# Spreading attention columns through DRAM instead of through TensorE in a two-block graph attention kernel

### Which function is being tuned?

```python
h = jnp.maximum(_layernorm(x), 0.0)                       # 32 graphs, 256 nodes, 256 features
# layer 0
Wh = h @ W
s_i, s_j = Wh @ a1, Wh @ a2
e = leaky(s_i[:, :, None] + s_j[:, None, :])
attention = softmax(where(adj > 0, e, -9e15), axis=1)
x = x + leaky(attention @ Wh)
h = jnp.maximum(_layernorm(x), 0.0)
# layers 1 and 2: gat_layer with 4 heads (then elu), then with 1 head
xl = (h @ W).reshape(B, N, H, F)
asrc, adst = einsum(xl, a_src), einsum(xl, a_dst)         # the columns
e = leaky_relu(asrc[:, :, None, :] + adst[:, None, :, :])
attn = softmax(where(mask[..., None], e, NEG_INF), axis=1)
out = einsum('bsdh,bshf->bdhf', attn, xl)
x = x + h_of_layer_2
```

### Which lines change?

Source columns of layer 0 for graphs 1, 2, 3 and of layer 2 for graphs 0, 1, 2 no longer go through TensorE: they are stored in DRAM by SyncE as they lie in SBUF and loaded back broadcast. Layer 1's columns are stored as they lie too, without a transpose and a copy. In DRAM a column then has the order (p, t), and ScalarE reads it with a stride of two elements. The small products that picked the folded vectors out of `folded` become transposes, and the picking is done by VectorE. The order of the work on all engines and the banks are new; the new order is shown only where the text needs it.

```diff
+SPREAD_0, SPREAD_2 = (0,), (3,)
-TURNS_BY_VECTOR = {(0, 2), (0, 3), (1, 2), (2, 0), (3, 0)}
+TURNS_BY_VECTOR = {(0, 0), (1, 2), (2, 0), (2, 3)}
...
+        def natural(columns):
+            return columns.rearrange("q p t -> q t p")
+        def by_tile(row):
+            return row.rearrange("q (t p) -> q t p", p=P)
...
-        def rows_out(eng, g, b):
-            if g >= 2:
-                eng.wait_ge(columns_out[g - 2], 16)
-            eng.wait_ge(rows1_ps, count(g))
-            copy(eng, rows1[g % 2][:], bank[b][0:H * T, 0:P]).then_inc(rows1_ready, 1)
...
-            def spread_1(g):
-                sp.wait_ge(rows1_ready, count(g))
-                sp.dma_start(columns[g], rows1[g % 2][:]).then_inc(columns_out[g], 16)
-                sp.wait_ge(columns_out[g], 16)
+            def store_columns_0(g):
+                sp.wait_ge(cols0_ready, count(g, T))
+                sp.dma_start(columns[g, 0], cols0[g][:, 0, :]).then_inc(columns_out[0][g], 16)
+            def load_columns_0(g):
+                sp.wait_ge(columns_out[0][g], 16)
+                sp.dma_start(src0[g][:], columns[g, 0].unsqueeze(0).broadcast_to([P, P, T])).then_inc(src0_in[g], 16)
+            def store_columns_1(g):
+                sp.wait_ge(cols1_ready, count(g, T))
+                sp.dma_start(columns[g, 1:1 + H].rearrange("h p t -> p h t"), cols1[g][:, 0]).then_inc(columns_out[1][g], 16)
+            def load_columns_1(g):
                 if g >= 2:
                     sp.wait_ge(y1_ready, count(g - 2, H * T))
-                sp.dma_start(src1[g % 2][:].rearrange("q h n -> q (h n)"), columns[g].rearrange("r p -> (r p)").unsqueeze(0)
-                             .broadcast_to([P, H * T * P])).then_inc(src1_in[g], 16)
+                sp.wait_ge(columns_out[1][g], 16)
+                sp.dma_start(src1[g % 2][:].rearrange("q h p t -> q (h p t)"), columns[g, 1:1 + H].rearrange("h p t -> (h p t)").unsqueeze(0)
+                             .broadcast_to([P, H * P * T])).then_inc(src1_in[g], 16)
+            def store_columns_2(g):
+                sp.wait_ge(xl2_ready[g], T)
+                sp.dma_start(columns[g, 1 + H].unsqueeze(2), xl2[g % 2][:, :, 0:1], allow_slow_non_contiguous=True).then_inc(columns_out[2][g], 16)
+            def load_columns_2(g):
+                sp.wait_ge(columns_out[2][g], 16)
+                sp.dma_start(src2[g][:], columns[g, 1 + H].unsqueeze(0).broadcast_to([P, P, T])).then_inc(src2_in[g], 16)
...
+            store_columns_0(1)
+            load_columns_0(1)
+            store_columns_0(2)
+            load_columns_0(2)
+            store_columns_0(3)
+            load_columns_0(3)
+            store_columns_1(0)
+            load_columns_1(0)
...
+                src, dst = natural(src0[g][:]) if b is None else bank[b][:, 0:NN], y0[g % 2][:, t, :]
+                act.wait_ge(*((src0_in[g], 16) if b is None else (bc0_ps, 1 + sum(i < g for i in SPREAD_0))))
+                act.activation(dst if b is not None else by_tile(dst), src, ACT.Prelu, bias=cols0[g][:, 1, t:t + 1],
...
-                act.activation(y1[slot(g, hd, Y1_SLOTS)][:, t, :], src1[g % 2][:, hd, :], ACT.Prelu,
+                act.activation(by_tile(y1[slot(g, hd, Y1_SLOTS)][:, t, :]), natural(src1[g % 2][:, hd]), ACT.Prelu,
...
+                else:
+                    for j in range(KC):
+                        last = dve.tensor_reduce(w[2][:, j::KC, 0:2], turned[:, j].rearrange("p s (k c) -> p k s c", c=KC), axis=mybir.AxisListType.X, op=ALU.add)
...
-                pick = ident[:].rearrange("p (q r) -> p r q", r=ROWS)[:, 0:2, :] if i == 1 else sums[:]
-                n = 2 * QUADS if i == 1 else 2 * H // KC
                 for c in range(KC):
-                    last = pe.matmul(bank[b][:, n * c:n * (c + 1)], folded[i][:, c * P:(c + 1) * P], pick, start=True, stop=True)
+                    last = turn(bank[b][:, c * P:(c + 1) * P], folded[i][:, c * P:(c + 1) * P])
...
-            def turn_columns(g, b, *before):
-                pe.wait_ge(cols1_ready, count(g, T))
-                free(before)
-                turn(bank[b][0:H * T, 0:P], cols1[g][:, 0].rearrange("p h t -> p (h t)")).then_inc(rows1_ps, 1)
...
-    columns = nc.dram_tensor("columns", (own, heads * tiles, P), F32, kind="Internal").ap()
+    columns = nc.dram_tensor("columns", (own, heads + 2, P, tiles), F32, kind="Internal").ap()
```

More of the change, by code:

```diff
@@ L335, in deliver @@
                 sp.dma_start(out[g][:, t, columns], x_sb[g][:, t, columns]).then_inc(out_done, 16)
[L337 to L340, removed]
+            store_columns_0(1)
[6 more added lines that the diff above has]
+            load_columns_1(0)
+            store_columns_1(1)
+            load_columns_1(1)
+            store_columns_1(2)
+            load_columns_1(2)
+            store_columns_1(3)
+            store_columns_2(0)
+            load_columns_1(3)
+            load_columns_2(0)
+            store_columns_2(1)
+            load_columns_2(1)
+            deliver(0, 0, 1)
+            store_columns_2(2)
+            deliver(0, 1, 2)
+            load_columns_2(2)
+            deliver(1, 0, 3)
+            deliver(1, 1, 4)
+            deliver(2, 0, 5)
+            deliver(2, 1, 6)
+            deliver(3, 0, 7)
             deliver(3, 1, 8, RIGHT)
@@ L446, in _ @@
             hT_half_out(act, 0, 1, 2)
-            prelu_0(0, 0, 7)
-            prelu_0(0, 1, 7)
+            hT_out(act, 0, 1, 5)
+            prelu_0(0, 0, 6)
+            prelu_0(0, 1, 6)
             exp_0(0, 0)
             exp_0(0, 1)
[L451 to L454, removed]
+            wh_out(act, 0, 0, 3)
+            wh_out(act, 0, 1, 4)
+            hp_out(0, 2)
+            hT_out(act, 0, 3, 5)
+            prelu_0(1, 0)
+            prelu_0(1, 1)
+            folded_out(act, 1, 4)
             exp_0(1, 0)
+            hT_out(act, 1, 0, 5)
             exp_0(1, 1)
[L457 to L462, removed]
+            prelu_0(2, 0)
+            prelu_0(2, 1)
             exp_0(2, 0)
-            hp_out(1, 1)
             exp_0(2, 1)
[L466 to L471, removed]
+            hp_out(1, 7)
+            wh_out(act, 2, 0, 6)
+            prelu_0(3, 0)
+            wh_out(act, 2, 1, 3)
+            prelu_0(3, 1)
+            folded_out(act, 2, 0)
             exp_0(3, 0)
-            hp_out(2, 4)
             exp_0(3, 1)
[L475 to L480, removed]
+            xl1b_out(act, 0, 0, 2)
+            hp_out(2, 5)
+            hT_out(act, 1, 1, 7)
             prelu_1(0, 0, 0)
@@ L548, in _ @@
+            prelu_2(0, 0)
+            prelu_1(3, 0, 1)
             exp_1(2, 3, 0)
[L549 to L552, removed]
+            prelu_2(0, 1)
+            p1T_out(act, 2, 1, 1)
+            elu_exp(2, 0, 4)
+            prelu_1(3, 1, 0)
             exp_1(2, 3, 1)
-            exp_2(0, 0, 0)
-            prelu_1(3, 0, 1)
-            prelu_1(3, 1, 0)
+            prelu_1(3, 1, 1)
+            p1T_out(act, 2, 2, 6)
@@ L569, in _ @@
[L569 to L572, removed]
-            exp_1(3, 2, 0)
+            elu_exp(2, 2, 2)
+            prelu_1(3, 2, 1)
+            exp_1(3, 1, 1)
+            prelu_1(3, 3, 0)
+            elu_exp(2, 3, 1)
+            exp_2(0, 1, 6)
+            exp_1(3, 2, 0)
+            prelu_2(1, 0)
+            prelu_2(1, 1)
+            exp_1(3, 2, 1)
+            p1T_out(act, 3, 0, 3)
+            p1T_out(act, 3, 1, 2)
@@ L574, in _ @@
             prelu_1(3, 3, 1)
-            exp_1(3, 2, 1)
+            xl2_out(act, 2, 1, 5)
+            xl1b_out(act, 3, 0, 0)
             exp_1(3, 3, 0)
+            exp_1(3, 3, 1)
+            exp_2(1, 0, 1)
+            xl1b_out(act, 3, 1, 0)
+            p1T_out(act, 3, 2, 2)
             elu_exp(3, 0, 4)
[L578 to L583, removed]
@@ L600, in _ @@
+            exp_2(1, 1, 7)
+            elu_exp(3, 1, 3)
+            prelu_2(2, 0)
+            prelu_2(2, 1)
+            elu_exp(3, 2, 1)
+            elu_exp(3, 3, 0)
+            xl2_out(act, 3, 1, 5)
+            exp_2(2, 0, 7)
+            exp_2(2, 1, 4)
+            prelu_2(3, 0, 3)
+            prelu_2(3, 1, 3)
+            exp_2(3, 0, 6)
             exp_2(3, 1, 5)
@@ L757, in _ @@
             centre(1, 0, 1)
-            masked_0(2, 1)
+            masked_0(1, 0)
+            self_loops(dve, 0)
+            wa_out(1, 2)
+            masked_0(1, 1)
+            cols_0(3, 1, 4)
+            recip_0(1)
+            row_scale_0(1)
+            wh_out(dve, 1, 0, 7)
+            wh_out(dve, 1, 1, 0)
+            self_loops(dve, 1)
+            cols_1(0, 2, 5)
+            masked_0(2, 0)
+            masked_0(2, 1)
+            xl1a_out(dve, 0, 0, 2)
+            xl1a_out(dve, 0, 1, 5)
@@ L794, in _ @@
-            masked_1(0, 1, 0)
-            hT_out(dve, 1, 2, 7)
-            recip_1(0, 0)
-            masked_1(0, 1, 1)
+            masked_1(0, 2, 1)
+            recip_1(0, 1)
+            p1T_out(dve, 0, 0, 1)
+            scale_1(0, 1)
+            masked_1(0, 3, 0)
```

(188 more changed lines are left out.)

431 lines of the change are left out of this document (139 added, 292 removed).

### What does the profiler show before the change?

One profiled execution on the slowest core, in us unless ns is written; L12 is line 12 of the kernel. 1 busy time (PEld: TensorE's weight loads), 2 busy tenths in 40 slices (PEclk: granted clock), 3 DMA queues, 4 the chain that ended last, 5 costly groups with the idle time before them and its releaser, 6 DMA issues. The chain is left out here.

```text
span 95.6 us, 1901 instructions; the slowest of 8 cores (94.0 to 95.6 us)
## 1 busy us (share of the span) xinstructions
PE 87.7 (92%) x472; PEld 71.0 (74%) x472; DVE 76.2 (80%) x312; ACT 68.7 (72%) x197; POOL 15.5 (16%) x31
## 2 busy tenths in 40 slices
PE   6979388999999999989999999999999999997870
PEld 2439174898788778868887888888988888886560
DVE  0553389889949879989999999999999996593770
ACT  4011038779378899999999999999899995706310
POOL 5033074965620040040000000000000000000000
PEclk9999999999999999999999999999999999999999
DMA  1989899910003501600440000800001011001033
GB/s 42 138 245 240 301 372 364 307 69 7 0 0 27 194 5 21 199 3 9 58 161 0 0 0 2 202 24 0 7 0 55 0 55 55 0 7 58 0 110 110
DMA packets 5178, 8.23 MB, mean 86 GB/s; under 512 B 656, under 2 KB 3120, under 8 KB 5168
## 3 DMA queue, kind: packets, MB, share of 16 engines
q1 hardware_dynamic: 5024, 8.11, 29.5%
q10 hardware_dynamic: 144, 0.00, 0.1%
HBM read 7.05 MB, written 1.06 MB: 85 GB/s over the span
## 5 line engine op out<-in xcount | busy, mean ns | idle before, releaser
L1026 PE MATMUL bank<-w_sb,hT 128*128 128x258 f32 (+2 forms) x96 | 23.4, 387 | 1.8 <-DVE hT L154 1.8
L1026 PEld LDWEIGHTS bank<-w_sb,hT 128*128 128x128 f32 x96 | 17.6, 190 | 5.2 <-DVE hT L154 2.2
L420 ACT ACTIVATE y<-y,shift 128x256 f32<-128x256 f32 x32 | 16.2, 509 | 0.0
L1085 PE MATMUL bank<-p1T,xl 128*128 128x256 f32 x64 | 16.0, 380 | 0.0
L1096 PE MATMUL bank<-w_sb,h2T 128*128 128x258 f32 x64 | 15.7, 383 | 0.0
L414 ACT ACTIVATE y<-src,cols 128x256 f32<-128x256 f32 x32 | 15.1, 509 | 0.3 <-DMA src<-columns 0.3
L665 DVE CUSTOM_DVE_ANT_0 y<-y,far 128x256 f32<-128x256 f32 x32 | 13.0, 413 | 0.9 <-ACT y L414 0.7
L959 PE MATMUL bank<-ident,y 128*128 128x128 f32 x80 | 12.6, 276 | 1.3 <-DVE y L261 1.0
L1096 PEld LDWEIGHTS bank<-w_sb,h2T 128*128 128x128 f32 x64 | 11.7, 190 | 1.7 <-issue 0.3
L959 PEld LDWEIGHTS bank<-ident,y 128*128 128x128 f32 x80 | 9.5, 141 | 4.5 <-DVE y L261 1.9
L1085 PEld LDWEIGHTS bank<-p1T,xl 128*128 128x128 f32 x64 | 11.4, 191 | 1.3
(11 more groups left out here) (70 smaller groups left out, 132.2 us busy)
## 6 DMA issues: line engine op xcount, KB each, us to landing
src<-columns SPq DMA_DIRECT2D x4, 512.0 KB, 4.4
adj_sb<-inputs SPq DMA_DIRECT2D x4, 256.0 KB, 8.8
w_sb<-inputs SPq DMA_DIRECT2D x2, 512.0 KB, 10.6
out<-x_sb SPq DMA_DIRECT2D x7, 128.0 KB, 1.7
x_sb<-inputs SPq DMA_DIRECT2D x3, 256.0 KB, 7.9
w1T_raw<-inputs SPq DMA_DIRECT2D x1, 512.0 KB, 8.8
w2T_raw<-inputs SPq DMA_DIRECT2D x1, 512.0 KB, 10.9
x_sb<-inputs SPq DMA_DIRECT2D x2, 128.0 KB, 2.4
```

The lines of the kernel that those rows point to most:

```text
L420: act.activation(y[:, t, :], y[:, t, :], ACT.Exp, bias=shift1[g][:, hd, t:t + 1], scale=-1.0, accum_out=den1[g][:, hd, t:t + 1]).then_inc( ...
L1026: last = pe.matmul(dst, hT[n][g % 2][:, c, t * P:(t + 1) * P], w[n][:, c, columns], start=(c == 0), stop=(c == KC - 1))
L1085: last = pe.matmul(bank[b][:, 0:NN], xl1[g % XL1_SLOTS][:, st, hd, :], pT[:, st * NN:(st + 1) * NN], start=(st == 0), stop=(st == T - 1))
```

### What were the times without the change?

| what | before |
|---|---|
| median of 3 executions | 97.61 us (97.35 to 99.37) |
| the profiled execution: its own time, and its span | 97.28 us, 95.6 us |
| TensorE busy | 87.7 us (92%), 472 products |
| VectorE busy | 76.2 us (80%) |
| ScalarE busy | 68.7 us (72%) |
| TensorE busy from 0 to 10, 10 to 20 us | 8.66, 7.72 us |
| granted TensorE clock | 1.0 in all slices |
| layer 0, graph 1: ScalarE reads the first spread | 15.8 us |
| layer 1, graph 0: load of the columns issued | 29.3 us |
| layer 1, graph 0: ScalarE reads them first | 33.6 us |

### What happened to the run time?

The changed kernel took 200.5 us (median of 4, 200.35 to 201.55); the kernel before took 98.49 us (median of 4, 97.35 to 99.44) on the same chip. The ratio is 2.059, with a 95% interval of 2.049 to 2.068. The prediction was 96.2 us. Medians here are of all executions, ratios only of those within 1.5% of the kernel's fastest in which the four cores of neither die ran behind the other four; so the two can differ a little.

The account below looks back on a forecast made before the run. The prediction took TensorE, VectorE and ScalarE, all full, to bound the kernel from about 20 to 80 us. From 97.6 us it took 3.4 off for transposes and added 2.0 for waiting: 96.2 us, 93.6 to 99.2 in 8 cases of 10.

Parts of the forecast that it names:

- What bounds the kernel before: From about 20 to 80 us, three full engines at once: TensorE 10.00, VectorE 9.84, ScalarE 10.00 us from 50 to 60.
- The sum: Whole kernel: 97.6 - 3.4 + 2.0 = 96.2 us, so slightly faster; faster by over 2% was given 0.38.
- What is taken away: Ten transposes of columns and six layer 2 spreads leave TensorE: 2.2 + 1.1 = 3.4 us, nearly all in or before the full stretch.
- The price of a round trip: Layer 0, graphs 1 to 3: store then load; small load lands in 2.4 us, graphs 2 to 3 us apart.
- The strongest way to the other side: Three round trips, stores in 8-byte pieces, 3 to 4 us each; layer 1 near 38 us, TensorE loses 5.5: 99.7 us.
- The wait behind the inputs: Layer 0's round trips queue with inputs until about 21 us; graph 1 at 24 to 25 us; TensorE loses 2.0 us.

### Why was the prediction wrong?

The main cause of the doubling is the form of the stores: columns written to DRAM in pieces of 4 or 8 bytes side by side. SyncE waited 103.7 us for ten such stores where it had waited 3.5 us for four stores of rows, and with whole rows of 512 B in their place, the same number of bytes to the same addresses, the kernel took 107.1 us instead of 200.5.

- What bounds the kernel before. The prediction said that three engines are full from 20 to 80 us. That held for TensorE in the kernel before, and for all three from 50 to 60 us. The sum took it that the changed kernel would still be bound by them, and it was not: TensorE was busy 1.45 of the 10 us from 20 to 30.
- What is taken away. The prediction took 3.4 us off TensorE for sixteen transposes. The two groups that these belong to did shrink by 3.4 us, but even with the stores made as whole rows and layer 0's round trips taken away TensorE was busy 87.5 us against 87.7, and the kernel took 100.6 us against 98.7. This term was too large: a transpose counted 0.19 to 0.23 us in its group, but the next product started 0.11 us after it, which makes about 2.0 us for the sixteen (an estimate from the starts in the trace of the kernel before). The busy time of a group of pipelined products is not the time that comes free when the group goes. Of the 2 to 3 us by which that kernel was still longer than the kernel before, 1.8 us of TensorE's time are lost from 60 to 70 us, where layer 2's first load of columns is waited for. No run took that away; the loads that were issued early in place of layer 0's round trips, which go in among the inputs, and the new order are still in it too.
- The price of a round trip. This is the step that failed. The prediction took 2 to 3 us for each, from the 2.4 us in which a load of 128 KB of inputs lands, and had no price of its own for the store. The only stores of columns in the kernel before were 8 rows of 512 B at 1.25 us. A time for a read was used as if it held for a store in pieces and a load together. In the changed kernel layer 0's three round trips took 16.2, 16.0 and 20.6 us from the store's issue to ScalarE's read, of which the stores were 9.8, 10.0 and 9.9 us.
- The strongest way to the other side. The prediction did name stores cut into pieces of 8 bytes, and made them 3 to 4 us per round trip and 99.7 us in all. The cause named was the right one and its size was wrong: SyncE waited 9 to 16.5 us for a single store. It also stopped at layer 0. Layer 2's stores, with pieces of 4 bytes, were the dearest, 43.2 us of waiting in three, and the prediction took their layer's transposes as pure gain.
- The wait behind the inputs. The prediction said that layer 0's round trips would run into the inputs in the one queue, had the first graph read at 24 to 25 us, and put the loss at 2.0 us. This term was of the right kind: with whole rows the first store still took from 15.67 to 20.49 us, and ScalarE read that graph at 25.7 us, after standing still for 6.9 us. But TensorE was then busy only 4.57 of the 10 us from 20 to 30, and taking layer 0's round trips away gave back 4.7 to 6.5 us. The other work that was to fill the hole did not. Without the slow stores the sum would therefore have been too low by several microseconds and its sign wrong.
- The clock. It was left out of the sum. When TensorE stood for several microseconds, its granted clock fell to 0.5, the 1.2 GHz level (all ten us from 50 to 60, with TensorE busy 1.66); the mean over the changed kernel is 0.77 where it was 1.00, and products with the weights of layer 2 took 468 ns in the mean instead of 383. TensorE's busy time rose from 87.7 to 104.7 us. Not all of it is the clock: that group's busy time rose by 32%, the mean of one product by 22%, so the products also overlapped less. It is a result of the waits and mostly goes with them: with whole rows the mean clock was 0.97 and TensorE was busy 90.4 us.

That it is the neighbourhood of the pieces is shown; why neighbours are slow is not. 128 pieces of 8 bytes took 2.8 to 3.6 us on one core side by side and 1.40 to 1.42 us at 64 B apart, with the same count, size and source, and with the pieces 64 B or more apart the whole kernel took 115.2 us. How wide the stretch is that small pieces must not share, and whether it matters which DMA engine writes which piece, was not tried. The Trainium skill, "DMA: Bandwidth & Descriptors", section "Specifications", says that below 512 B the DMA reads, modifies and writes back. That could explain why pieces in one stretch wait for each other, but no run here shows the reading back. What the runs do show is that being under 512 B costs these stores nothing when no other piece is near: 128 spaced pieces of 8 B took 1.42 us and 128 pieces of 512 B 1.54 us.

That the delay lies behind the last packet is shown by the 528 packets that were through in 1.5 us of a store of 9.4 us. The Trainium skill, the same page, section "Anatomy of one DMA — SWDGE (gpsimd) path", says of transfers that GpSimd issues that the semaphore is raised only when the last byte is confirmed landed in the target memory. These stores were issued by SyncE, but the trace agrees with that rule: the completion came about 8 us after the last packet.

### What carries over to other kernels?

Before a store to DRAM is put on a path where something waits for it, look at its smallest contiguous piece and at what lies beside it. Here one transpose and one small copy, which turned layer 1's columns into rows of 512 B, made a 1.25 us store out of one of 6.7 to 15 us; they were cheap and not overhead. A price for a transfer is to be read from a transfer of the same direction and the same form of pieces: the number of bytes says little. And what a short instruction costs a full, pipelined engine is to be read from the start of the next one, here 0.11 us, and not from its share of the group's busy time.

### What did the runs show of the hardware that was not expected?

- A store of 1 KB in 256 neighbouring pieces of 4 B took 6.4 to 7.3 us on one core and 8.7 to 16.2 us with eight cores doing the same; 64 KB in 128 pieces of 512 B took 1.55 us.
- Eight cores, each writing to its own tensor, slow each other in this form and hardly with whole rows: 12.2 against 6.9 us in the median for the pieces of 4 B, 1.33 against 1.23 us for rows. The pieces of 8 B at 64 B apart, 1.4 us alone, took 2.4 us in the median of eight and up to 7.0; the other cores may have been in their slow stores then, which was not separated.
- Loads of columns are slow beside them: for 128 KB 6.7 us in the median in the changed kernel, 4.2 with rows, and 2.9 us by themselves. A load of 512 KB, 4.4 us in the kernel before, took 8.3 us when it was issued 0.4 us ahead of a store of 512 pieces of 8 B, and 21.6 us when it was issued 0.7 us behind one of 256 pieces of 4 B.
